# Top-p graph attention on one core: a guess from the mass above the sorted elements starts the searches, and 56 candidates are sorted in the second rank stage

## The diff under test

Rows now carry a mass: the norm that the rank stage writes for a hard row is the scale from its sorted elements (for a hard row the half step of the cut becomes zero, and the sum runs over the elements that lie above the end of what was sorted), and it is gathered with the row's other values. From the total, the largest element and this mass `guess` computes a first trial value. In the first step the sum below the guess and the sort follow at once; in the second, `narrow` corrects the trial twice, each time after a sum over the whole row. The four halvings, the chord and its sum are gone, and with them the trial sums that ScalarE did for two of the tiles. In the second step 56 elements below the trial are sorted for a hard tile, not 40. The part of the row from which each MAX8 takes its 8 is scattered more finely (k=32, not 8). In the second rank stage 56 candidates are sorted for each row, not 64. One step of the rank's bookkeeping is merged. The order of the search steps within the sweep is new.

```diff
-    TOPS = [24] + [64] * (STEPS - 1)
+    TOPS = [24] + [56] * (STEPS - 1)
-    MOST = max(TOPS)
+    MOST = 64
...
-    FIRST = 4
-    NEXT = 40
-    BIAS = 10.0
+    NEXTS = [40] + [56] * (STEPS - 1)
+    AHEAD_OF = [(25.0,)] + [(15.0, 10.0, 24.0)] * (STEPS - 1)
...
-        rest_in = ebuf[:, 0:N // UNIT, :].rearrange("p a b -> p (a b)").rearrange("p (k c e) -> p c k e", k=8, c=N // CHUNK)
+        rest_in = ebuf[:, 0:N // UNIT, :].rearrange("p a b -> p (a b)").rearrange("p (k c e) -> p c k e", k=32, c=N // CHUNK)
...
-        part_in = part_rest.rearrange("p (k c e) -> p c k e", k=8, c=HALF // CHUNK)
+        part_in = part_rest.rearrange("p (k c e) -> p c k e", k=32, c=HALF // CHUNK)
...
-                    for dst, src in ((hrefs, ref_dram), (htops, top_dram[s])):
+                    for dst, src in ((hrefs, ref_dram), (htops, top_dram[s]), (hmasses, norm_dram[s])):
...
+                        nc.gpsimd.indirect_dma_start(
+                            out=hmass[:], out_offset=None, in_=norm_dram[s],
+                            in_offset=bass.IndirectOffsetOnAxis(ap=gid[:, 1:2], axis=0),
+                            bounds_check=N - 1, oob_is_err=False).then_inc(g["h_mass"], 16)
...
-                        pool.wait_ge(g["h_ref"], r * (PT * 32) + (c + 1) * 32)
+                        fetched = c + 2 if c < PT else c + 1
+                        pool.wait_ge(g["h_ref"], r * (PT * 48) + fetched * 48)
...
-                            if p < PAIRS - 2:
-                                for e, n in tried_pieces(i % 2 * MU + u):
-                                    try_piece(r, p + 2, e, n)
...
+            def share(out):
+
+                link(v.scalar_tensor_tensor(out=out, in0=hthird[:], scalar=1 / 3, in1=hthird[:], op0=ALU.add, op1=ALU.mult))
+
+            def guess(st, sums, top_, mass, ref, number):
+
+                here = slice(st, st + 1)
+                link(v.tensor_reduce(ttotal[:, here], sums, AX.X, ALU.add))
+                v.tensor_scalar(ttarget[:, here], ttotal[:, here], TOP_P, None, ALU.mult)
+                v.tensor_scalar(tupper[:, here], top_, 1.0001, None, ALU.mult)
+                v.tensor_scalar(tround[:, st, 0:1], ref, 2.0 ** -22, None, ALU.mult)
+                link(v.reciprocal(hin[:], mass))
+                link(v.scalar_tensor_tensor(out=hout[:], in0=ttotal[:, here], scalar=hin[:], in1=tupper[:, here],
+                                            op0=ALU.subtract, op1=ALU.add))
...
+                link(v.reciprocal(tinv[:, here], hout[:]))
...
+                link(v.tensor_scalar(tgoal[:, here], haim[:], tinv[:, here], 1.0, ALU.mult, ALU.min))
...
+                link(v.tensor_scalar(hguess[:], hguess[:], telem[:, here], AHEAD_OF[s][0], ALU.mult, ALU.mult))
+                link(v.tensor_tensor(hguess[:], hguess[:], tgoal[:, here], ALU.add))
+                link(v.tensor_scalar(hthird[:], hguess[:], 1.0, 2 / 3, ALU.min, ALU.mult))
+                share(tnow[:, st, 0:1])
+                link(v.tensor_scalar(ttry[:, here], tnow[:, st, 0:1], tunit[:, here], None, ALU.mult))
+
+            def narrow(st, e):
+
+                here, now = slice(st, st + 1), tnow[:, st, :]
+                link(v.scalar_tensor_tensor(out=haim[:], in0=hpart[:, 0:1], scalar=hpart[:, 1:2], in1=tinv[:, here],
+                                            op0=ALU.add, op1=ALU.mult))
...
+                link(v.scalar_tensor_tensor(out=ttry[:, here], in0=hguess[:], scalar=tlow[:, st, 0:1], in1=tunit[:, here],
+                                            op0=ALU.add, op1=ALU.mult))
...
-                        for k in range(1, FIRST + 1):
-                            halve(weights, rest, k)
-                        chord()
-                        above(weights, rest)
-                        settle_chord()
+                        guess(0, hsum[:, bass.ds(turn, 1), :].rearrange("p o u -> p (o u)"), htop_out[:], hmass_out[:], href_out[:], gid_out[:, 0:1])
                         below(weights, rest)
...
-                        if n < 2 * FIRST:
-                            halve(c, 1 + n // 2, n % 2)
+                        if n < 4:
+                            part_sum(c, n % 2, ALU.is_lt)
+                            if n % 2 == 1:
+                                narrow(tile_slot(c), n // 2)
+                        if n in (4, 6):
+                            part_sum(c, (n - 4) // 2, ALU.is_lt)
+                        if n in (5, 7):
+                            part_largest((n - 5) // 2)
                         if n == 8:
-                            chord(c)
-                        if n in (9, 10):
-                            chord_step(c, n - 9)
-                        if n in (11, 13):
-                            part_sum(c, (n - 11) // 2, ALU.is_lt)
-                        if n in (12, 14):
-                            part_largest((n - 12) // 2)
-                        if n == 15:
                             tile_sort(c)
...
-                    FIRST_PAIR = {k: k for k in range(18)}
-                    FIRST_PAIR[19] = 18
-                    WITHIN = {0: 5, 1: 6, 3: 7, 4: 8, 5: 9, 6: 10, 9: 11, 10: 12, 12: 13, 14: 14, 16: 15, 17: 16, 18: 17, 19: 18}
-                    BEGIN_AT, SUMMED_AT, FOURTH_AT = 14, (21, 30), 31
+                    FIRST_PAIR = {0: 0, 2: 1, 4: 2, 6: 3, 8: 4, 9: 5, 11: 6, 12: 7, 14: 8, 16: 9, 18: 10, 19: 11}
+                    ONE_AHEAD = {22: 0, 27: 1}
+                    WITHIN = {0: 2, 2: 3, 5: 4, 6: 5, 8: 6, 10: 7, 13: 8, 15: 9, 17: 10, 19: 11}
+                    BEGIN_AT = 14
```

More of the change, by code:

```diff
@@ L84, in gnn_kernel @@
     LOWEST = -1e30
+    LEAST = 1e-30
     PAIRS = NB // 2
@@ L230, in gnn_kernel @@
         ttarget = sb("ttarget", [P, 2])
-        tsums = sb("tsums", [P, 2, FIRST + 1])
         tupper = sb("tupper", [P, 2])
-        troot = sb("troot", [P, 2])
         ttry = sb("ttry", [P, 2])
-        tneg = sb("tneg", [P, 2])
         tnumber = sb("tnumber", [P, 2])
         tround = sb("tround", [P, 2, 2])
[L238 to L242, removed]
+        tinv = sb("tinv", [P, 2])
+        tgoal = sb("tgoal", [P, 2])
+        telem = sb("telem", [P, 2])
+        tunit = sb("tunit", [P, 2])
+        tnow = sb("tnow", [P, 2, 2])
+        thigh = sb("thigh", [P, 2, 2])
+        tlow = sb("tlow", [P, 2, 2])
+        hmass = sb("hmass", [P, 1])
+        hmass_out = sb("hmass_out", [P, 1])
+        hmasses = sb("hmasses", [P, 2])
+        hthird = sb("hthird", [P, 1])
+        hguess = sb("hguess", [P, 1])
+        hin = sb("hin", [P, 1])
+        hout = sb("hout", [P, 1])
+        hspan = sb("hspan", [P, 2])
+        hfrom = sb("hfrom", [P, 2])
+        hto = sb("hto", [P, 2])
+        hslope = sb("hslope", [P, 1])
+        haim = sb("haim", [P, 1])
+        hrun = sb("hrun", [P, NEXTS[-1]])
+        hkeep = sb("hkeep", [P, NEXTS[-1]])
         parts = sb("parts", [P, TB, 6])
@@ L577, in _ @@
             link(nc.gpsimd.memset(htops[:], 1.0))
+            link(nc.gpsimd.memset(hmass[:], 1.0))
+            link(nc.gpsimd.memset(hmasses[:], 1.0))
             for p in range(PAIRS):
@@ L709, in kept_copies @@
                         link(nc.gpsimd.tensor_copy(htop_out[:], htop[:]))
+                        link(nc.gpsimd.tensor_copy(hmass_out[:], hmass[:]))
                         nc.gpsimd.tensor_copy(href_out[:], href[:]).then_inc(g["h_ref"], 1)
@@ L1261, in stats_half @@
                     nc.scalar.activation(top_exp[:, i * TB:(i + 1) * TB], top_rel[:], ACT.Exp)
-                    nc.scalar.activation(ehalf[:], half[:], ACT.Exp).then_inc(g["st_ehalf"], 1)
+                    nc.scalar.activation(ehalf[:], half[:], ACT.Exp, scale=-0.5).then_inc(g["st_ehalf"], 1)
                 def rank_block(i, prev, more, turn):
@@ L1414, in _ @@
                     sweeps = act.value_load(count[0:1, 0:1], min_val=1, max_val=SWEEPS)
[L1416 to L1433, removed]
                     def tile_cut(r, c):
@@ L1537, in _ @@
             v = nc.vector
+            def share(out):
[9 more added lines that the diff above has]
+                                            op0=ALU.subtract, op1=ALU.add))
+                v.tensor_scalar(tround[:, st, 1:2], tround[:, st, 0:1], -1.0, None, ALU.mult)
+                link(v.tensor_scalar(hout[:], hout[:], 1e-20, None, ALU.max))
+                v.tensor_scalar(haim[:], ttotal[:, here], 1.0 - TOP_P, None, ALU.mult)
+                v.tensor_scalar(tunit[:, here], tupper[:, here], 1.5, None, ALU.mult)
+                link(v.reciprocal(tinv[:, here], hout[:]))
+                v.tensor_tensor(tround[:, st, 0:1], tround[:, st, 0:1], tround[:, st, 1:2], ALU.max)
+                v.tensor_copy(tnumber[:, here], number)
+                link(v.tensor_scalar(tgoal[:, here], haim[:], tinv[:, here], 1.0, ALU.mult, ALU.min))
+                v.tensor_scalar(telem[:, here], tupper[:, here], tinv[:, here], None, ALU.mult)
+                link(v.tensor_scalar(hthird[:], tgoal[:, here], 2 / 3, None, ALU.mult))
```

(102 more changed lines are left out.)

151 lines of the change are left out of this document (20 added, 131 removed).

## The program it belongs to

```python
def _top_p_attention(X, W1, W2, W3):
    q = X @ W1.T @ W2.T
    k = X @ W3.T
    probs = softmax(q @ k.T / TAU)
    idx = argsort(-probs)
    sp = take_along_axis(probs, idx)
    cs = cumsum(sp)
    keep_sorted = cs - sp < TOP_P                 # 0.9
    A = probs * mask(idx, keep_sorted)
    return A / maximum(A.sum(-1), 1e-12)

R = adj + eye(N); R = R / R.sum(-1)
Z = 0; Xf = X; Xa = X
for n in range(2):
    A = _top_p_attention(Xa, W1, W2, W3)
    Xf = R @ Xf
    Xa = A @ Xa
    Z = Z + Xf @ U1[n].T + Xa @ U2[n].T
x = layernorm(x + layernorm(X + Z) * ln_g + ln_b)
```

## Where the time went without the edit

| | |
|---|---|
| time, median of 3 | 1705.38 us (1704.26 to 1706.78) |
| time of the profiled execution | 1707.06 us |
| its span | 1704.9 us |
| TensorE busy | 1536.4 us (90%) |
| VectorE busy | 1319.2 us (77%) |
| ScalarE busy | 813.6 us (48%) |
| GpSimd busy | 235.6 us (14%) |
| mean granted TensorE clock | 0.948 |

### One profiled run, no edit

The page is one execution under the profiler, slowest core; times in us unless marked ns, Lnnn a source line. Parts: engine busy times, 40 slices in busy tenths (PEclk is TensorE's granted clock), DMA queues, the critical chain, the costliest instruction groups (busy, mean ns, idle before and its releaser), DMA issues. The chain is left out here.

```text
span 1704.9 us, 18073 instructions
## 1 busy us (share of the span) xinstructions
PE 1536.4 (90%) x4753; PEld 886.7 (52%) x4753; DVE 1319.2 (77%) x3739; ACT 813.6 (48%) x1301; POOL 235.6 (14%) x272
## 2 busy tenths in 40 slices
PE   7999999877999999998999999995267988988996
PEld 4555556434555555554555656653134544544553
DVE  6788888656677777776899999998968788796554
ACT  4555555312555555564444444443122836734444
POOL 2010210212000000001011111122210211311322
PEclk9999999988999999999999999997578999998998
DMA  7466666462455555555566666670000000000000
GB/s 260 173 152 151 182 190 181 109 236 96 163 187 187 188 197 203 203 203 201 184 167 171 162 195 195 196 175 1 2 3 1 1 7 7 8 1 8 7 7 13
DMA packets 53084, 211.92 MB, mean 124 GB/s; under 512 B 22096, under 2 KB 30864, under 8 KB 32512
## 3 DMA queue, kind: packets, MB, share of 16 engines
q1 hardware_dynamic: 49728, 210.59, 39.6%
q0 software_dynamic: 3264, 0.30, 0.2%
HBM read 206.63 MB, written 4.48 MB: 124 GB/s over the span
## 5 line engine op out<-in xcount | busy, mean ns | idle before, releaser
L1272 ACT ACTIVATE psL<-psL,umax 128x1024 f32<-128x1024 f32 x256 | 278.5, 1088 | 296.2 <-DVE umax L1755 288.3
L1761 DVE MAX8 cand<-psL 128x8 f32<-128x256 f32 (+1 forms) x640 | 371.9, 583 | 56.9 <-PE psL L904 46.9
L903 PE MATMUL psL<-kA,mq 128*128 128x512 f32 x512 | 297.5, 581 | 3.0 <-ACT psL L1272 1.6
L873 PE MATMUL psO<-adj_in,xf 128*128 128x512 f32 x512 | 241.6, 596 | 4.9 <-POOL adj_in L608 4.9
L873 PE MATMUL psO<-adj_in,xn 128*128 128x512 f32 x512 | 242.5, 597 | 3.6 <-DMA adj_in<-in_adjT 1.9
L1084 PE MATMUL psO<-ebuf,xn 128*128 128x512 f32 x512 | 241.7, 593 | 0.0
L2028 DVE SCALAR_TENSOR_TENSOR ebuf<-ebuf 128x1024 f32<-128x1024 f32 x128 | 156.7, 1225 | 99.1 <-PE psO L1084 92.6
L904 PE MATMUL psL<-kB,mq 66*128 66x512 f32 x512 | 202.5, 395 | 0.0
L1450 ACT ACTIVATE ebuf<-psL 128x1024 f32<-128x1024 f32 x128 | 129.6, 1019 | 150.6 <-PE psL L1126 109.6
L1382 ACT ACTIVATE ebuf<-psL 128x1024 f32<-128x1024 f32 x128 | 131.0, 1023 | 134.2 <-PE psL L1053 134.2
L1138 PE MATMUL psO<-xf,xa 128*128 128x512 f32 x340 | 167.0, 615 | 12.4 <-DVE xf L2257 9.4
(11 more groups left out here) (366 smaller groups left out, 2051.8 us busy)
## 6 DMA issues: line engine op xcount, KB each, us to landing
adj_in<-in_adjT SPq DMA_DIRECT2D x128, 1024.0 KB
adj_in<-in_adj SPq DMA_DIRECT2D x32, 2048.0 KB, 7.7
xaT<-in_xT SPq DMA_DIRECT2D x4, 512.0 KB, 5.3
xa_dram<-xa SPq DMA_DIRECT2D x8, 256.0 KB, 7.9
out<-t SPq DMA_DIRECT2D x8, 256.0 KB
list_dram<-ids,place POOLq DMA_INDIRECT x64
rel_prob<-cut_dram SPq DMA_DIRECT2D x32, 2.0 KB
cut_dram<-ncut SPq DMA_DIRECT2D x16, 2.0 KB
```

Of the source, the lines that this page charges most:

```text
L873: last = nc.tensor.matmul(psO[:], fs[:, j, :], adj_in[:, r % RING, j % JQ, :], start=(j == 0), stop=(j == JT - 1))
L903: nc.tensor.matmul(o, qA[:, t * P:(t + 1) * P], kA[:, c:c + BI], start=True, stop=False)
L1272: nc.scalar.activation(ps[:], ps[:], ACT.Exp, bias=umax[:, bass.ds(i * UB + k, 1)], scale=1.0, accum_out=usum[:, bass.ds(i * UB + k, 1)]). ...
L1761: last = v.max(cand[:, t % 2, at + c * 8:at + c * 8 + 8], psL[(turn + k) % 3][:, c * WIDE:(c + 1) * WIDE])
```

## Measured

The edit saved 1.8% of the run time.

| | before | after |
|---|---|---|
| time, median | 1705.95 us (1704.26 to 1706.78) | 1676.18 us (1673.48 to 1677.02) |
| ratio to before | | 0.9824, 95% interval 0.9807 to 0.9841 |
| span of the profiled execution | 1704.9 us | 1675.2 us |
| TensorE / VectorE busy | 1536.4 / 1319.2 us | 1529.5 / 1255.8 us |
| ScalarE busy | 813.6 us | 778.8 us |

29.8 us faster. No bisection and no second sweep ran: the sweep has 128 masks in both traces.

The account below looks back on a forecast made before the run. VectorE's search was taken to bound the lone search and much of the sweep, TensorE the first stage and second rank stage. Gains 1 + 3 + 12 + 12 + 10 + 2 = 40 us gave 1665 us, range 1645 to 1686.

Parts of the forecast that it names:

- First stage: Hard tile's search on VectorE: TensorE's aggregation matmuls run until about 402 us with the flag behind them; end moves about 1 us.
- Second rank stage: Sorting candidates: TensorE is busy throughout, so less sorting mostly becomes VectorE idle time; 3 us gained, nearly all in the tail.
- The lone search: First tile's search in the second stage: six half-row sums go (14.4 us), sort rounds cost about 2 us; 12 us less.
- The sweep: Sweep over the mix: 12 us from the first pair, 10 from two later tiles, 2 from better granted clock.
- The first pair: Sweep's first pair of blocks: the second tile is searched wholly inside it; 12 us less.
- The later pairs: Two later tiles lose three sums each inside their pair, 7 us, partly hidden by matmuls; 5 us gained each.
- ScalarE's relief: Sweep: ScalarE's trial sums vanish too; no gain of their own was counted for this.
- The clock: Sweep: better granted clock with less idle, 0.78 in the first stretch; 2 us gained.
- The strongest other side: One row outside the 56 sorted elements: fallback about 130 us, time about 1795 us; many hard rows: second sweep. Slower: 0.06.

## Afterwards

### Why the prediction came out right, and where it was off

The time forecast was 1665 us, 1645 to 1686; measured was 1676.18, so the range held and the direction was right. The gain was 29.8 us against 40, and most of what was missing is in the sweep. The main cause of the gain: VectorE has fewer sums over rows of exponentials, at the two places where it holds up everything else. Those are the search of the second stage's first tile, which stands alone (10.4 us of gain), and the sweep over the mix, where VectorE also does the masks, one pass over each unit of 1024 columns (16.5 us, of which ScalarE's relief and the clock have shares told below). The sweep goes in pairs of blocks, 32 units to a pair; in each of the first three pairs one tile is searched. In the sweep ten half-row sums of 2.4 us went, and with the guess and the narrowings counted VectorE is busy 12.4 us less. With twelve such sums put back in the sweep alone, it took 23.7 us more and the kernel 1702.91 us (beside a before of 1711.91). That the search steps also stand in a new order was tried for one step only, told below.

**First stage, 1 us forecast.** The step was: the search ends earlier, but TensorE's aggregation matmuls run on to about 402 us and the flag comes behind them. That is what the trace shows: the search's work ended at 379.9 us, VectorE idled 24.85 us, and the next stage began 2.4 us earlier. The 26.8 us by which VectorE was done earlier gave next to nothing there.

**Second rank stage, 3 us forecast.** The step was: VectorE at 97% busy looks like the limit, but TensorE issues without a gap, so sorting 56 candidates and not 64 pays only in the tail. Right: six blocks take 278.32 us before, after, and with 64 candidates put back, while VectorE's busy time in them goes from 268.9 to 258.2 and back to 268.6 us. The tail is 1.5 us shorter, half the forecast; with 64 back it is 1.7 us longer, and this stretch scatters by up to 1.0 us.

**The lone search, 12 us forecast, 10.4 measured.** Six half-row sums less are 14.4 us, and two more sort rounds with a wider threshold cost 1.9 us, both as forecast. Off was that the guess and the narrowings would cost only what the old small steps did. The guess takes 4.1 us where the old start took 1.4, and the two narrowings take 3.2 and 3.8 us, being chains of operations on one or two elements per partition, some 0.2 us a link. Together they cost about 2 us more than what they replaced.

**The sweep, 24 us forecast with the clock, 16.5 measured.** The first pair gained 9.4 us of 12; the same search standing alone gained 10.4, so the cost of the guess and the narrowings is likely in this too, but no run took it apart. The later pairs gained 7.1 us where 10 were forecast, and there a step of the prediction failed. It took ScalarE's trial sums simply as gone, and counted for each of two tiles only the three sums that it loses inside its own pair. But part of what ScalarE did now falls to VectorE: for each of these tiles, two half-row sums and a narrowing a pair ahead, where one sum stood before. So each tile lost two sums in all, and the narrowings came on top. One such step stood, 7.6 us long, right ahead of the next block's query in VectorE's order. 11.4 us lay between two masks, TensorE waited 4.3 us for the second, and the stretch between the third and fourth block's queries became 3.9 us longer than before the change, although VectorE is busy 47.3 us in it and 47.7 before. With that step three units later the sweep was 8.4 us shorter and the kernel took 1670.56 us (beside a before of 1711.01, ratio 0.9767 against 0.9824); without these steps at all, 14.2 us shorter and 1664.91 us. So the place alone cost more than the 2.9 us by which the later pairs fell short. It does not explain the 2.6 us missing in the first pair, whose length did not change with it.

In that same step the half-row sum took 3.36 us, not 2.35, and a one-element operation 1.11 us, not 0.22. GpSimd's timeline has beside them two additions; five of the fourteen such additions from the sweep on take 1.26 to 1.29 us, seven 2.13 to 2.28 us, and only the one shown second here and its like two blocks later 3.21 us:

```profile
1335.82 2.13 POOL L781 TENSOR_TENSOR t<-t,shift 128x512 f32<-128x512 f32 x1
1338.03 3.21 POOL L782 TENSOR_TENSOR t<-t,xn 128x512 f32<-128x512 f32 x1
```

The second and VectorE's one-element operation end together, at 1341.2 us. The Trainium skill, "SBUF — State Buffer", section "SBUF: two separate sides", says that VectorE with two SBUF inputs and a GpSimd operation that reads SBUF take turns on one shared pair of ports, each for a whole instruction; the rows agree, both engines' operations being longer here than where they don't meet. The same lengthening (3.35 us for the sum, 1.11 us for the small operation) is there two blocks later. With the step three units later the sum took 2.34 us, but two other operations of VectorE met the additions and took 0.81 and 1.64 us where they take 0.42 and 0.74 elsewhere: 1.3 us of lengthening in place of 1.9. So this is a small part of what the place cost; no run separated it from the rest.

**ScalarE's relief, nothing forecast by itself.** This term was put at nothing, and was not nothing. Before the change ScalarE waited up to 9.66 us in its order for a trial value of VectorE, with exponentials behind it; taken out of the kernel before, its passes gave 5.6 us in the sweep (7.3 us timed). Put into the kernel after, without that wait, they cost 0.2 us in the sweep. So part of the sweep's gain would also have come by this way; how the 16.5 us divide between this and the fewer sums was not separated.

**The clock, 2 us forecast.** TensorE's granted clock rose from 0.948 to 0.957 on average, and the same 4753 matmul instructions are busy 6.9 us less. That is all in the sweep: its 951 matmuls are busy 324.1 us before and 316.8 after, while TensorE's other time there falls from 59.0 to 49.7 us. So 7.3 of the 16.5 us show as shorter matmuls, more than forecast, and 9.3 as less waiting. It also came elsewhere than forecast: in the stretch between the first two queries the granted clock was 0.76 before and 0.77 after, between the second and third it rose from 0.94 to 0.97, between the fourth and fifth from 0.94 to 1.00. The 9.4 and 7.1 us above hold this share already, so it does not add to them; no run changed the clock alone.

**The strongest other side**, a tile with an unsettled row and its 130 us of bisection, or a second sweep, did not happen: neither is in the trace.

### What to carry to other kernels

An engine at 97% busy need not set the pace: compare the length of a whole block in two traces, or look whether the other engine issues without gaps, before counting what a lighter engine brings. When work is taken from an engine, list where each part of its result is now made and at which point in the order of the engine that takes it over; a step of 7.6 us between two handoffs can cost more by its place than by its length. A wait on another engine inside an in-order queue costs what stands behind it, however idle the engine looks: 9.66 us of idle here held up two exponentials.

### What was not expected of the hardware

The six blocks of the second rank stage took 278.32 us in three kernels with 268.9, 258.2 and 268.6 us of work on VectorE, equal to 0.01 us. And of GpSimd's fourteen additions of 128x512 from the sweep on, five took 1.26 to 1.29 us, seven 2.13 to 2.28 us and two 3.21 us; those two stood beside VectorE's half-row sum, which itself went from 2.35 to 3.36 us.
